# Moving VectorE's multiplication of the pooled sums behind the row weights in a recommender kernel

## What was changed

The block that multiplies the flipped pooled sums goes from the middle of VectorE's tick to its end, so that in its tick the row weights of that tick come first. No instruction is added, removed or resized.

```diff
@@ -1136,20 +1136,6 @@
                 if z.a == 0 and z.within:
                     wait(dve, pooled, z.n + 1)
                     dve.reciprocal(inv_sum[:, :], ps_totals).then_inc(inv_ready, 1)
-                z = t.ago(9)
-                if z.a == 0 and z.within:
-
-                    wait(dve, rows_flipped, z.n + 1)
-                    rows = 4 // plan.halves
-                    to = pooled_t[:, :, :].rearrange("p k (a g s) -> p k a g s", a=4, g=G)
-                    to = to[:, :, rows * z.half:rows * (z.half + 1), :, bass.ds(z.column, 1)]
-                    for kind in range(2):
-                        these = [x.rearrange("p (g a k) -> p k a g", g=G, k=2)[:, kind, 0:rows, :]
-                                 for x in (pool_cols, inv_sum[:, :])]
-                        last = dve.tensor_tensor(to[:, kind, :, :, :].rearrange("p a g s -> p a (g s)"),
-                                                 these[0], these[1], ALU.mult)
-                    last.then_inc(pooled_taken, 1)
-
                 if isinstance(t.q, int) and t.q == 4:
...
@@ -1177,6 +1163,19 @@
                                                         scalar=cur_t[:, bass.ds(z.row(g), 1)],
                                                         in1=w_base[:, :], op0=ALU.mult, op1=ALU.add)
                     last.then_inc(w_row_ready, 1)
+                z = t.ago(9)
+                if z.a == 0 and z.within:
+
+                    wait(dve, rows_flipped, z.n + 1)
+                    rows = 4 // plan.halves
+                    to = pooled_t[:, :, :].rearrange("p k (a g s) -> p k a g s", a=4, g=G)
+                    to = to[:, :, rows * z.half:rows * (z.half + 1), :, bass.ds(z.column, 1)]
+                    for kind in range(2):
+                        these = [x.rearrange("p (g a k) -> p k a g", g=G, k=2)[:, kind, 0:rows, :]
+                                 for x in (pool_cols, inv_sum[:, :])]
+                        last = dve.tensor_tensor(to[:, kind, :, :, :].rearrange("p a g s -> p a (g s)"),
+                                                 these[0], these[1], ALU.mult)
+                    last.then_inc(pooled_taken, 1)
```

## What the kernel has to compute

```python
u = user_table[uid]
cur = jnp.concatenate([mat_table[mid], cat_table[cat]], axis=1)
hist = jnp.concatenate([mat_table[historical_mid], cat_table[historical_cat]], axis=2)
cur_e = jnp.broadcast_to(cur[:, None, :], hist.shape)
comb = jnp.concatenate([cur_e, hist, cur_e - hist, cur_e * hist], axis=2)
h = jax.nn.sigmoid(comb @ lau_w1 + lau_b1)
h = jax.nn.sigmoid(h @ lau_w2 + lau_b2)
aw = (h @ lau_w3 + lau_b3)[..., 0]
masked = jnp.where(mask == 1, aw, NEG)
scores = jax.nn.softmax(masked, axis=-1) * maskf
lau = jnp.einsum('bt,bte->be', scores, hist)
hmean = jnp.einsum('bt,bte->be', maskf, hist) / jnp.sum(maskf, axis=1, keepdims=True)
x = _bn(jnp.concatenate([u, cur, lau, hmean], axis=-1), bn0_g, bn0_b)
x = jax.nn.leaky_relu(_bn(x @ mlp_w1 + mlp_b1, bn1_g, bn1_b), 0.1)
x = jax.nn.leaky_relu(_bn(x @ mlp_w2 + mlp_b2, bn2_g, bn2_b), 0.1)
return x @ mlp_w3 + mlp_b3
```

## Baseline

| what | value |
|---|---|
| time, median of three (range) | 919.0 us (918.58 to 920.36) |
| profiled execution: own time, span | 916.08 us, 913.6 us |
| granted TensorE clock, mean | 0.972 |
| busy: TensorE, weight loads | 810.4 us (89%), 638.8 us (70%) |
| busy: VectorE, ScalarE, GpSimd | 631.0 us (69%), 443.1 us (48%), 624.1 us (68%) |
| TensorE idle before the first-layer products (L620) | 44.3 us, of it 42.7 us put down to "issue" |
| VectorE idle before the multiplication (L1149), in front of 64 instructions | 77.5 us, released by the flip (L670) |
| gathers from the item table: count, issue to landing | 416, 3.4 us |

### Profiler output for the unedited kernel

How to read it: one execution, slowest core, us unless ns; L and a number is a source line. 1 busy time by engine, 2 the same in 40 slices (tenths; PEclk the granted TensorE clock), 3 DMA queues, 4 the chain that set the end, 5 groups by cost and what they waited for, 6 DMA issues and landing times. The chain is left out here.

```text
span 913.6 us, 22995 instructions
## 1 busy us (share of the span) xinstructions
PE 810.4 (89%) x7403; PEld 638.8 (70%) x7403; DVE 631.0 (69%) x2148; ACT 443.1 (48%) x1460; POOL 624.1 (68%) x662
## 2 busy tenths in 40 slices
PE   3778998999999997999899998999899989999971
PEld 2466777877777775877677776777677767777431
DVE  8588998867777675777577676777577767766251
ACT  4125554455555553555455554555455545555310
POOL 6487777777777777777777777777777777750001
PEclk9879999999999999999999999999999999999985
DMA  7232222233333224222222232322332322220000
GB/s 170 28 43 34 37 33 35 36 37 38 37 38 36 36 37 39 37 36 36 38 37 39 36 39 36 38 38 36 39 38 35 38 37 37 37 21 2 1 0 0
DMA packets 45637, 33.05 MB, mean 36 GB/s; under 512 B 17965, under 2 KB 35245, under 8 KB 45485
## 3 DMA queue, kind: packets, MB, share of 16 engines
q0 software_dynamic: 18944, 19.31, 21.4%
q1 hardware_dynamic: 26397, 11.50, 5.2%
q10 hardware_dynamic: 144, 0.41, 0.1%
HBM read 31.07 MB, written 0.11 MB: 34 GB/s over the span
## 5 line engine op out<-in xcount | busy, mean ns | idle before, releaser
L477 POOL DMA_INDIRECT hist<-in_L_rec_mat_table,idx_ring x416 | 428.6, 1030 | 137.8 <-issue 126.5
L847 ACT ACTIVATE t<-ps_z,z_bias 128x102 f32<-128x102 f32 (+12 forms) x1024 | 257.9, 362 | 257.3 <-PE ps_z L620 257.1
L620 PE MATMUL ps_z<-hist_t,w_row 128*128 128x102 f32 (+12 forms) x2048 | 254.1, 278 | 44.3 <-issue 42.7
L620 PEld LDWEIGHTS ps_z<-hist_t,w_row 128*128 128x128 f32 x2048 | 239.8, 193 | 54.0 <-issue 52.0
L1131 DVE TENSOR_SCALAR one_hot<-cat_rows,cat_id 125x256 bf16<-125x256 f16 x1024 | 214.8, 296 | 10.7 <-issue 5.9
L1176 DVE SCALAR_TENSOR_TENSOR w_row<-w_raw,cur_t,w_base 128x256 f32<-128x256 f32 x512 | 211.4, 473 | 0.9
L676 PEld LDWEIGHTS ps_hist<-cat_part,one_hot 125*128 125x128 bf16 x2048 | 175.1, 100 | 45.0 <-issue 33.9
L662 PE MATMUL ps_z<-t,w_sb 128*128 128x403 f32 (+3 forms) x512 | 206.1, 526 | 0.0
L477 POOL DMA_INDIRECT hist<-in_L_rec_cat_table,idx_ring x160 | 170.6, 1066 | 48.8 <-issue 48.5
L676 PE MATMUL ps_hist<-cat_part,one_hot 125*128 125x192 bf16 x2048 | 192.8, 248 | 2.8 <-ACT hist_t L858 2.1
L1116 DVE TENSOR_REDUCE hist<-ps_hist 128x128 f32<-128x384 f32 x128 | 71.1, 555 | 115.6 <-PE ps_hist L676 92.8
(11 more groups left out here) (168 smaller groups left out, 404.1 us busy)
## 6 DMA issues: line engine op xcount, KB each, us to landing
cat_rows<-cat_slots SPq DMA_DIRECT2D x128, 62.5 KB
hist<-in_L_rec_mat_table,idx_ring POOLq DMA_INDIRECT x416, 3.4
hist<-in_L_rec_cat_table,idx_ring POOLq DMA_INDIRECT x160, 2.6
mw<-in_L_rec_mlp_w SPq DMA_DIRECT2D x1, 768.0 KB
w_raw<-in_L_rec_lau_w SPq DMA_DIRECT2D x1, 512.0 KB, 5.7
mw<-in_L_rec_mlp_w SPq DMA_DIRECT2D x1, 512.0 KB
tok_raw<-in_r_mask ACTq DMA_DIRECT2D x1, 400.0 KB, 3.2
tok_raw<-in_r_historical_mid SPq DMA_DIRECT2D x1, 400.0 KB, 4.1
```

The lines of the kernel that those rows point to most:

```text
L477: pool.indirect_dma_start(dst, None, table[:, :], bass.IndirectOffsetOnAxis(idx, axis=0)).then_inc(done, 16)
L620: last = pe.matmul(ps_z1[z.two][m][:, at:at + width], w_row[:, z.two, g, m * P:(m + 1) * P], hist_t[:, z.pair, g, first:first + width], st ...
L847: last = act.activation(t1[:, z.two, m, at:at + width], ps_z1[z.two][m][:, at:at + width], ACT.Tanh, scale=0.5, bias=z1_bias[:, m, bass.ds ...
```

## Forecast, written ahead of the run

The prediction took TensorE to bound the kernel where the change acts. 1.10 us saved per unit over 26 gaps gave 28.6 us, about 27 us with some shorter: 919 less 27, 892 us, between 888 and 900.

## Measured

Change in run time: -3.2%.

The changed kernel takes 889.93 us (median of four, 886.34 to 893.52) against 919.23 us: 0.968 of the time before, 95% interval 0.9631 to 0.9729. The profiled execution took 892.57 us (span 890.6 us) against 916.08 us (span 913.6 us). The granted TensorE clock of the after runs lies between 0.956 and 0.965; the profiled execution has 0.956, that of before 0.972. The experiments were measured later, together with 13 more runs of the kernel before (median 920.12 us); one of these, 927.93 us, is a slow one and counts in no ratio.

The account below looks back on a forecast made before the run.

Parts of the forecast that it names:

- The gap that no row explains: TensorE's idle 0.93 us once per unit before the first-layer products; claimed to be waiting for VectorE's row weights.
- the two hand-overs: TensorE, one-hot products to next tick's first-layer products: 1.32 us mostly, 2.42 us once per unit; 1.10 us saved per unit.
- 26 gaps: TensorE's once-per-unit 2.42 us stretches in ticks 25 to 125; 28.6 us saved together, about 27 us with some shorter.
- The next bound: GpSimd's gathers: last unit's first quarter there 27.8 us before TensorE's flip; saving beyond some 28 us waited away.
- The rival: VectorE's denser work slows each of 576 gathers about 0.05 us, taking back 28 us; kernel stays 919 us; little chance.

## Looking back

### Why the prediction was right

The main cause. Once per unit (four ticks of the software pipeline) VectorE stood still for TensorE's flip of the pooled sums, with the row weights (which TensorE needs at the front of its next tick) queued behind the multiplication that needs the flip, though they don't need it. TensorE flips late in its tick, so the row weights came after TensorE had nothing else left to do. With the wait for the flip put back in front of the row weights, and all else as changed, the kernel takes 921.25 us, 0.9996 of the kernel before (0.9961 to 1.0031; 920.12 us in the same measurement); without it 889.93 us. Conversely, the multiplication at its old place but one tick later, when its input is long there, gives 889.35 us. The wait ahead of independent work is the cause, and not the order as such.

The gap that no row explains. The prediction read the releaser of TensorE's idle 0.93 us, which the profile puts down to "issue", from the two timelines: the row weights ended at 489.11 us and TensorE started at 489.21 us. That reading was right: between 200 and 800 us 24 such waits, one per unit, are gone, and with the wait alone put back there are 24 again, most of 0.69 us.

The size. 1.10 us a unit was forecast from the two hand-overs (2.42 less 1.32 us); a unit in which the engines' loop doesn't turn (every 16 ticks it branches back) now takes 22.82 instead of 23.96 us, 1.14 us less. Of it 0.90 us is the wait and 0.24 us the multiplication's own time in front of the row weights, since with the wait back and the multiplication still behind, a unit takes 23.72 us. The multiplication did move into time that VectorE waited through: 0.90 us of waiting is left behind it.

The sum. 26 gaps were to give 28.6 us, and about 27 us with some gaps shorter; the medians differ by 29.3 us. The forecast of 892 us holds, but the sum was simpler than what happens. In the two profiled executions the 21 units without a turn saved 23.3 us, and the five with a turn lost 2.0 us: the wait went there too, but TensorE's clock fell to its 1.2 GHz level behind all five turns after the change and behind one before, some 12 us more of full speed lacking. So this pair differs by 23.5 us only. That the medians differ by more has much to do with the clock, by estimate: the 12 later runs of the kernel before that count have a mean granted clock of 0.967, the four of the changed kernel one of 0.9605, some 6 us of 900 us, where the profiled pair (0.972 and 0.956) lacks some 14 us. The prediction left the turns and the clock out; that the clock's loss and the other time saved at the turns come near to cancelling over the medians is luck. Nor is it shown that the change makes the clock fall more often: with the wait put back, at the old pace of the units, it fell behind all five turns as well.

The next bound. The prediction set a limit of some 28 us: the gather for the last unit was there 27.8 us before TensorE flipped its rows, and a larger saving would be waited away. It took the gathers to keep their times. They did not: GpSimd's last gather started at 801.23 instead of 813.59 us, and the lead is still 18.1 us. So nothing was waited away there. The limit as given was wrong, on the safe side: with the wait put back, at the time of the kernel before, the last gather started at 805.98 us, so a lead that is read from one execution is firm only to some 8 us. That the gathers are the next bound is borne out: in the kernel with a loop body of 32 ticks, at 876.85 us, the same gather is issued only 6.1 us before its rows are flipped, 3.4 us of it for landing, and TensorE once waits 0.8 us for a gather.

The rival. VectorE's denser work was to slow each gather by 0.05 us, 28 us in all. That was not seen: the 576 gathers were busy for 586.2 us after and 599.2 us before. Nor does the change seem to make them faster, for they don't follow the kernel's pace: they took 590.3 us with the wait put back (921.25 us), 582.3 us with the multiplication one tick later (889.35 us) and 590.4 us with the longer loop body (876.85 us). What differs is the number of gathers that take over 1.5 us in place of the usual 0.94 us: behind 190 us 17 before and 9 after, and 6, none and 11 in the other three. Why those take longer stays open.

### What to carry to other kernels

In an engine's in-order program, a wait for another engine delays all that is queued behind it: put the work that others need next, and that doesn't need the awaited result, in front, and the result's consumer into the last slack before its deadline, or a tick later. Where the profile says "issue" for the idle time of the busiest engine, compare the start behind the gap with the ends of what it reads on other engines. Once such a gap is gone, look at the loop's turns and the clock behind them, and at how far the feeding queue is still ahead.

### What was not expected of the hardware

A turn of the loop costs TensorE 4.5 to 6.2 us in the changed kernel. It stands idle for 2.4 to 2.8 us with no releaser in the trace, and not for the row weights: at the turn where it starts again at 437.24 us, these had ended at 434.31 us. Behind the pause the granted clock falls to 0.50 for 3.4 to 6.8 us; with the loop body doubled, and two turns instead of five, the kernel takes 876.85 instead of 889.93 us. The idle time alone doesn't decide about the clock: a turn of the kernel before with 2.73 us of it kept the full clock, one of the changed kernel with 2.47 us lost it. Nor does the pace of the units: the clock fell behind one of five turns in the kernel before, behind five of five with the wait put back, and behind four of five with the multiplication one tick later. What does decide stays open.

The Trainium skill ("TensorE: Matmul & The Clock Gate", section "HAM oscillation — how this bites in real kernels") tells of a loop in which TensorE waits in each pass and then starts cold; the trace agrees in that every fall lies behind a turn, though the waits told of there are for a DMA and of some 3 to 5 us, and those of the changed kernel 2.4 to 2.8 us with no releaser. The Trainium skill also says ("Runtime: NRT & Kernel Launch", section "Instruction fetch mechanics") that a taken branch to a target that is not at hand forces a fetch before the program goes on; no run here shows whether the 2.4 to 2.8 us are that.

The clock also hides small gains. With the wait put back and the multiplication behind the row weights, each unit is 0.24 us shorter than in the kernel before, some 6 us in all, and yet the medians of the two hardly differ (921.25 and 920.12 us); the runs that count spread over 12 to 13 us in either kernel, and the shorter ones mostly have the higher clock.
